# A four-layer graph network over eight graphs: the first and last rounds in orders of their own, first loads ahead of the weights, last store in halves

**Profile.** How to read it: one execution, slowest core, us unless ns; L and a number is a source line. 1 busy time by engine, 2 the same in 40 slices (tenths; PEclk the granted TensorE clock), 3 DMA queues, 4 the chain that set the end, 5 groups by cost and what they waited for, 6 DMA issues and landing times. The chain is left out here.

```text
span 1536.7 us, 46198 instructions
## 1 busy us (share of the span) xinstructions
PE 1377.7 (90%) x18202; PEld 1159.2 (75%) x18300; DVE 1262.2 (82%) x2669; ACT 1123.9 (73%) x1409; POOL 597.9 (39%) x766
## 2 busy tenths in 40 slices
PE   3978999999999999999999999999899999988572
PEld 1646878879787888879787787879788797867472
DVE  1534888898889989898898988898898988897695
ACT  2647849987698859978598757978499867956381
POOL 0212151536425442437315542436406363362123
PEclk9999999999999999999999999999999999999696
DMA  3011206031421206022331305112250404101320
GB/s 101 29 55 56 98 16 154 4 119 53 112 56 56 98 20 153 16 82 89 71 99 38 115 20 139 29 56 98 55 131 2 149 23 84 29 29 58 72 57 16
DMA packets 53788, 105.01 MB, mean 68 GB/s; under 512 B 15553, under 2 KB 32066, under 8 KB 52546
## 3 DMA queue, kind: packets, MB, share of 16 engines
q1 hardware_dynamic: 53570, 101.93, 23.9%
HBM read 37.95 MB, written 4.19 MB: 27 GB/s over the span
## 5 line engine op out<-in xcount | busy, mean ns | idle before, releaser
L825 ACT ACTIVATE arena<-Q,kbig 128x1024 fp8e4<-128x1024 f32 x480 | 512.6, 1138 | 29.3 <-PE op L2032 21.3
L1916 PE MATMUL sp<-xT,aT 128*128 128x512 f32 x512 | 256.3, 624 | 27.0 <-DVE nmax L1165 18.8
L1376 DVE TENSOR_TENSOR arena<-arena,mask 128x768 int32<-128x768 int32 (+1 forms) x288 | 252.6, 904 | 23.7 <-ACT arena L825 23.4
L591 POOL TENSOR_TENSOR MVf<-MVf,RSf 128x136 f32<-128x136 f32 (+1 forms) x80 | 56.6, 708 | 448.4 <-DVE MVf L1338 343.1
L1165 DVE CUSTOM_DVE_ANT_0 arena<-sp,arena 128x1024 f32<-128x1024 f32 x128 | 156.3, 1221 | 85.1 <-ACT arena L745 84.3
L548 POOL TENSOR_SCALAR vare<-mv 128x1 f32<-128x1 f32 x128 | 68.9, 538 | 397.7 <-DVE mv L1193 397.7
L2027 PE MATMUL op<-PCf,arena 128*128 128x102 bf16 x4096 | 204.5, 210 | 13.5 <-DVE arena L1376 13.5
L2006 PE MATMUL pj<-PCf,mask 128*128 128x136 bf16 (+1 forms) x3072 | 205.1, 227 | 12.2 <-issue 6.5
L1360 DVE TENSOR_SCALAR arena<-Q,kneg 128x1024 fp8e4<-128x1024 f32 x288 | 213.3, 796 | 0.0
L2027 PEld LDWEIGHTS op<-PCf,arena 128*128 128x128 fp8e4 x4096 | 197.8, 98 | 19.6 <-issue 14.2
L2006 PEld LDWEIGHTS pj<-PCf,mask 128*128 128x128 fp8e4 x3072 | 198.8, 98 | 18.2 <-issue 15.7
(11 more groups left out here) (132 smaller groups left out, 2012.6 us busy)
## 6 DMA issues: line engine op xcount, KB each, us to landing
Q<-QR SPq DMA_DIRECT2D x96, 512.0 KB, 5.1
adj_in<-in_adj_dram SPq DMA_DIRECT2D x64, 512.0 KB, 6.5
mask<-maskN SPq DMA_DIRECT2D x8, 1024.0 KB, 5.2
XA<-in_x_dram SPq DMA_DIRECT2D x8, 512.0 KB, 5.1
out_dram<-y_out SPq DMA_DIRECT2D x8, 512.0 KB, 4.5
mask<-maskN SPq DMA_DIRECT2D x8, 128.0 KB, 4.1
att<-in_L_gnn_a_dram SPq DMA_DIRECT2D x16, 0.1 KB, 1.5
a<-in_L_gnn_a_dram SPq DMA_DIRECT2D x8, 0.5 KB
```

The source lines that it names most:

```text
L825: act.activation(G[:, h % 2, j, :], Q[n % NQ][:, :], ACT.Relu, scale=STEEP, bias=kbig[:, j, h:h + 1], saturate=False).then_inc(s.relu_done, 1)
L1376: dve.tensor_tensor(G_bits[:, h % 2, words], G_bits[:, h % 2, words], mask_bits[:, words], ALU.bitwise_and).then_inc(s.g_ready, 1)
L1916: pe.matmul(SP[:, n * HALF:(n + 1) * HALF], aT[:, 128 * i:128 * i + 128], xT[:, n * HALF:(n + 1) * HALF], start=True, stop=False)
```

**Old kernel.**

| what | before |
|---|---|
| median of 3 runs | 1535.93 us (1534.50 to 1540.16) |
| profiled execution: its time, its span | 1538.78 us, 1536.7 us |
| TensorE matmul busy | 1377.7 us (90% of the span) |
| VectorE busy | 1262.2 us (82%) |
| ScalarE busy | 1123.9 us (73%) |
| GpSimd busy | 597.9 us (39%) |
| load of 512 KB of rows (XA), issue to landing | 5.1 us |
| load of 512 KB of edges (adj_in), issue to landing | 6.5 us |
| store of 512 KB of output, issue to landing | 4.5 us |

**Computes.**

```python
def layer01(h, adj, a):                        # layers 0 and 1, a: 4 scales
    e = leaky(einsum('kd,bid,bjd->kbij', a, h, h), 0.2)
    s = -9e15; s = where(adj == k + 1, e[k], s)  # k = 0..3
    return softmax(s) @ h
def layer2(h, adj):                            # 4 heads of 32
    xp = h @ W.T + b
    s = leaky(a_src[j] + a_dst[i], 0.2) + where((adj > 0) | eye, 0, -inf)
    return softmax(s) @ xp
def layer3(h, adj):                            # 8 heads of 16
    e = leaky(e_i + e_j, 0.2) * exp(-0.1 * (max(adj) - adj))
    return elu(softmax(where(adj == 0, -inf, e)) @ (h @ W))
for layer in (layer0, layer1, layer2, layer3):
    x = layernorm(x + layer(x, adj))
```

**Modification.** Calls with parts left out are replaced by two functions on every engine: `opening(first, second)` stands for the first two rounds and `closing(last_but_one, last)` for the last two. `together` keeps its three graphs and its parts, and its order is written anew on every engine, so the six full rounds in the middle change too. SyncE loads one scale, the first rows and the first edges, and only then the other weights. The preparation of weights moves on TensorE and VectorE behind the first graph's layer 0, in other accumulators; ScalarE does one small exponential before it waits. The last graph is normalised on VectorE, stored in two halves, and the flag's work is moved ahead of the end. The same operations are computed.

```diff
@@ sync @@
-            for k in range(4):
-                sp.dma_start(a01[:, k:k + 1], a0[k, :]...).then_inc(weights_in, 16)
...
+            def store_half(b, g, hf):
+                half = slice(4 * hf, 4 * hf + 4)
+                sp.wait_ge(s23[3].x_done, T * b + 4 * hf + 4 + CREDIT)
+                sp.dma_start(out_v[g][:, half, :], Y[:, half, :]).then_inc(out_stored if hf else half_stored, 16)
...
+            def opening(first, second):
+                first_scale()
+                load_x(*first)
+                load_edges(*first, 0)
...
+                load_edges(*first, 7)
+                weights()
+                load_edges(*second, 0)
+                load_x(*second)
...
+            def closing(last_but_one, last):
...
+                store(*last_but_one)
+                store_half(*last, 0)
+                store_half(*last, 1)
@@ every engine @@
-            together((0, 0), None, None)
-            together((1, 1), (0, 0), None)
+            opening((0, 0), (1, 1))
             together((2, 2), (1, 1), (0, 0))
             with pe.Fori(1, B - 2) as g:
                 together((g + 2, g + 2), (g + 1, g + 1), (g, g))
-            together(None, (7, 7), (6, 6))
-            together(None, None, (7, 7))
+            closing((6, 6), (7, 7))
@@ scalar @@
-            act.wait_ge(weights_in, 16 * n_weight_dmas)
+            act.activation(warm[:, :], ones[:, 0:1], ACT.Exp)
+            act.wait_ge(first_in, 16)
@@ tensor, the full round (a part) @@
-                    scores(1, *middle, 2)
-                    weighted(1, middle[0], 0)
-                    weights_turned(1, middle[0], 1)
-                    products(L3, behind[0], 2, 0)
-                    products(L3, behind[0], 2, 1)
-                    mask_products(L3, behind[0], 2)
-                    edges_turned(middle[0], 1)
-                    scores(1, *middle, 3)
+                weighted(1, middle[0], 0)
+                scores(1, *middle, 2)
+                mask_products(L3, behind[0], 2)
+                edges_turned(middle[0], 1)
+                weights_turned(1, middle[0], 1)
+                products(L3, behind[0], 2, 0)
+                products(L3, behind[0], 2, 1)
+                scores(1, *middle, 3)
@@ tensor, opening (a part) @@
+                weights_turned(0, first[0], 7)
+                turn_weights()
+                rows_turned(1, first[0], 0)
+                weighted(0, first[0], 7)
+                prepare_scores()
...
@@ tensor, closing (a part) @@
+                products(L2, last[0], 3, 1)
+                spread(0)
+                heads_turned(L3, last[0], 0)
...
@@ vector, closing (a part) @@
+                statistics(L2, last[0], 0)
+                kinds_of_edges()
...
+                statistics(L3, last[0], 1)
+                normal_rows(last[0], 0)
+                normal_rows(last[0], 1)
+                kinds_flag()
@@ vector @@
+            def normal_rows(b, hf):
+                s = s23[3]
+                if hf == 0:
+                    dve.wait_ge(out_stored, 16 * (b + CREDIT))
+                dve.wait_ge(s.rstd_ready, 2 * b + hf + 1)
+                for i in range(4 * hf, 4 * hf + 4):
+                    dve.tensor_scalar(Y[:, i, :], Zb[:, i, :], mvb[:, i, 0:1], rstdb[:, i:i + 1],
+                                      ALU.subtract, ALU.mult).then_inc(s.x_done, 1)
```

More of the change, by code:

```diff
@@ L446, in together @@
[L446 to L459, removed]
@@ L473, in together @@
[L473 to L480, removed]
+                load_x(*ahead)
+                load_edges(*ahead, 0)
+                load_query(L3, behind[0], 3)
+                load_query(L3, behind[0], 4)
+                load_edges(*ahead, 1)
@@ new lines, in together @@
+                load_edges(*ahead, 2)
+                load_query(L3, behind[0], 5)
+                load_query(L3, behind[0], 6)
+                load_edges(*ahead, 3)
+                load_query(L3, behind[0], 7)
+                copy_mask(middle[0])
+                load_edges(*ahead, 4)
+                load_edges(*ahead, 5)
+                load_query(L2, middle[0], 0)
+                load_edges(*ahead, 6)
+                load_query(L2, middle[0], 1)
+                load_query(L2, middle[0], 2)
@@ L656, in together @@
[L656 to L667, removed]
+                root(0, middle[0], 4)
@@ new lines, in together @@
+                root(0, middle[0], 5)
+                normal(0, middle[0], 4)
+                normal(0, middle[0], 5)
+                root(0, middle[0], 6)
+                normal(0, middle[0], 6)
+                root(0, middle[0], 7)
+                normal(0, middle[0], 7)
+                combine(L3, behind[0], 0)
+                root(1, middle[0], 0)
+                root(1, middle[0], 1)
+                combine(L3, behind[0], 1)
+                combine(L3, behind[0], 2)
+                root(1, middle[0], 2)
@@ new lines, in together @@
+                normal(1, middle[0], 0)
+                root(1, middle[0], 3)
+                normal(1, middle[0], 1)
+                combine(L3, behind[0], 3)
+                combine(L3, behind[0], 4)
+                combine(L3, behind[0], 5)
+                combine(L3, behind[0], 6)
+                normal(1, middle[0], 2)
+                normal(1, middle[0], 3)
+                root(1, middle[0], 4)
+                normal(1, middle[0], 4)
+                root(1, middle[0], 5)
+                root(1, middle[0], 6)
@@ new lines, in together @@
+                normal(1, middle[0], 5)
+                normal(1, middle[0], 6)
+                root(1, middle[0], 7)
+                normal(1, middle[0], 7)
+                root_half(L3, behind[0], 0)
+                root(0, ahead[0], 0)
+                normal_half(behind[0], 0)
+                root_half(L3, behind[0], 1)
+                combine(L2, middle[0], 0)
+                normal(0, ahead[0], 0)
+                normal_half(behind[0], 1)
+                combine(L2, middle[0], 1)
@@ L1003, in together @@
[L1003 to L1011 removed]
+                pt_copy(0, middle[0], 7)
+                cast(L3, behind[0], 0, 0)
+                cast(L3, behind[0], 1, 1)
+                xt(1, middle[0], 0)
@@ new lines, in together @@
+                steps(L3, *behind, 0, 0)
+                steps(L3, *behind, 0, 1)
+                cast(L3, behind[0], 1, 0)
+                steps(L3, *behind, 1, 0)
+                xt(1, middle[0], 1)
+                edges(middle[0], 0)
+                steps(L3, *behind, 1, 1)
+                lift(1, *middle, 0)
+                square(*middle, 7)
+                expo(1, *middle, 0)
+                steps(L3, *behind, 2, 0)
+                pt_copy(1, middle[0], 0)
+                lift(1, *middle, 1)
@@ new lines, in together @@
+                steps(L3, *behind, 2, 1)
+                expo(1, *middle, 1)
+                steps(L3, *behind, 3, 0)
+                lift(1, *middle, 2)
+                steps(L3, *behind, 3, 1)
+                edges(middle[0], 1)
+                pt_copy(1, middle[0], 1)
+                expo(1, *middle, 2)
+                steps(L3, *behind, 4, 0)
+                lift(1, *middle, 3)
+                steps(L3, *behind, 4, 1)
+                expo(1, *middle, 3)
+                edges(middle[0], 2)
@@ new lines, in together @@
+                pt_copy(1, middle[0], 2)
+                steps(L3, *behind, 5, 0)
+                lift(1, *middle, 4)
+                steps(L3, *behind, 5, 1)
+                pt_copy(1, middle[0], 3)
+                expo(1, *middle, 4)
+                edges(middle[0], 3)
+                steps(L3, *behind, 6, 0)
+                lift(1, *middle, 5)
+                steps(L3, *behind, 6, 1)
+                pt_copy(1, middle[0], 4)
+                edges(middle[0], 4)
+                expo(1, *middle, 5)
@@ new lines, in together @@
+                steps(L3, *behind, 7, 0)
+                lift(1, *middle, 6)
+                edges(middle[0], 5)
+                pt_copy(1, middle[0], 5)
+                steps(L3, *behind, 7, 1)
+                expo(1, *middle, 6)
+                lift(1, *middle, 7)
+                pt_copy(1, middle[0], 6)
+                edges(middle[0], 6)
+                expo(1, *middle, 7)
+                xt(0, ahead[0], 0)
+                square(*ahead, 0)
+                pt_copy(1, middle[0], 7)
@@ new lines, in together @@
+                xt(0, ahead[0], 1)
+                edges(middle[0], 7)
+                lift(0, *ahead, 0)
+                square(*ahead, 1)
+                below_zero(behind[0], 0)
+                expo(0, *ahead, 0)
+                lift(0, *ahead, 1)
+                xtb(L2, middle[0], 0)
+                below_zero(behind[0], 1)
+                xtb(L2, middle[0], 1)
+                square(*ahead, 2)
+                expo(0, *ahead, 1)
+                lift(0, *ahead, 2)
+                pt_copy(0, ahead[0], 0)
@@ new lines, in together @@
+                query_rows(L2, middle[0])
```

(196 more changed lines are left out.)

1838 lines of the change are left out of this document (1114 added, 724 removed).

**Outcome.** Faster: a run takes 1.5% less time than it did.

The changed kernel takes 1513.43 us (median; 1508.03 to 1516.43), against 1535.61 us before beside it: a ratio of 0.9848, 95% interval 0.9829 to 0.9867, or 22 us less. The profiled execution took 1512.97 us, its span is 1511.2 us; before, the span was 1536.7 us, so the two traces differ by 25.5 us.

What follows compares the result with a forecast made beforehand. The prediction took TensorE to set the pace in the middle (152.46 of 160 us busy) and costed opening and end apart. Gains 14 + 5 + 5 + 1 = 25 us from 1536 gave 1511 us, range 1486 to 1532.

Steps and rivals of the forecast that it cites:

- 14 us in the opening: Start, first graph: rows and edges issued some 17 us sooner, weight preparation moved behind layer 0; net gain about 14 us.
- 5 in the full rounds: Six full rounds in the middle, paced by TensorE: gain of 5 us, with a wide margin either way.
- 5 behind the last statistics: End: normalisation on VectorE about 3 us in place of 7.5, smaller store landing about 1 us sooner; gain 5 us.
- 1 in the last graph's layer 2: Lonely layer 2 of the last graph, a chain that another order shortens little: gain of 1 us.
- the direction: Whole kernel: faster by over 0.5%, chance 0.81; within 0.5%, 0.10; slower by over 0.5%, 0.09.
- the largest term: The opening's net gain of about 14 us, from rows and edges issued sooner and the weight preparation moved.
- the preparation's price: Opening: weight preparation takes 4.6 us in front; moved behind layer 0, 3 us of it is still charged.
- some of the 7.5 us in 160: Full rounds: TensorE is busy 152.46 of 160 us; a new order can win only the remaining 7.5, or lose more.
- the opposite risk: Six full rounds: new order makes TensorE wait 6 us more in each, 36 us, giving 1552 us; slower's chance 0.09.
- its own parts, 7.5 - 3 and 1: End: normalising takes about 3 us on VectorE in place of 7.5; the smaller store lands about 1 us sooner.

**Why the prediction was right, and where its terms were off.**

The main cause of the 22 us is the start: the kernel no longer issues and prepares all small weights before the first graph's rows. The load of the rows was issued at 1.21 us in place of 18.15, their transposes started at 5.51 us in place of 24.00, and with the weights alone put back in front the kernel took 1530.04 us in place of 1513.43. Put back one at a time, the four pieces of the change are worth 16.6 us (the weights behind the first loads), -6.0 (the new order of the full rounds), 6.5 (the last graph's normalisation and store) and 6.7 (one line of the last layer 3), 23.8 us in all.

The forecast was 1511 us in 1486 to 1532, from gains of 14 us in the opening, 5 in the full rounds, 5 behind the last statistics and 1 in the last graph's layer 2. The traces have 20.0, -2.1, 11.8 and -4.2 in the stretches that these terms fall in. Two terms were too small and two had the wrong sign; that they met within 3 us is luck, while the direction and the largest term are not.

**The opening: 14 us were forecast, 18.5 to 20 came.** The mechanism was right, and it needs both halves: loads moved ahead with the preparation left in front made the kernel 4 us slower (ratio 1.0029, 1.0017 to 1.0041), since the preparation then waited for the weights until 23.66 us. The mis-sized step is the preparation's price. The forecast took it to cost 4.6 us in front and charged 3 us of that in its new place. In front it held the first transposes up by only 1.5 us, as the run with the weights in front and the preparation deferred shows (22.46 in place of 24.00 us); most of it had run while the rows were still on their way. In the new place no cost is seen: from the first transposes of the first graph's rows to those of the second graph's it was 109.3 us before and 109.2 after. The order of that stretch is new too, so a small cost may hide behind a gain. The Trainium skill ("DMA: Bandwidth & Descriptors", "Rules for kernel authors") advises to issue a DMA early and to wait for it late. This trace agrees: the weights, issued from 31.28 us on, are first used by TensorE at 56.83 us, and it doesn't stand for them. The run with early loads alone shows that here the place of the wait counts as much as the place of the issue.

**The six full rounds: a gain of 5 us was forecast, a loss came.** The new order alone, in the kernel before, cost 6.6 us (ratio 1.0043, 1.0024 to 1.0061), and with the old order put back into the changed kernel it took 1507.38 us, 6 us less. The step that failed is that a new order would win some of the 7.5 us in 160 in which TensorE was idle. The rounds outside clock losses are nearly the same in both orders, 1050 to 1053 us for six; but once a round, while layer 3's keys are prepared, TensorE has 3 to 4 us of idle time in about 12, and in some rounds the granted clock falls there to half for some microseconds. The traces put 5.1 to 8.5 us of such losses into the six rounds of the new order, and 1.7 to 5.1 into those of the old. So the opposite risk that the prediction named, 6 us more of waiting in each full round, had the right place and sign, but the whole price was a sixth of its 36 us, and most of it was clock and not waiting. That the loss goes with the new order is shown by the timed run; that it is mostly the clock is read from eight traces and from the clock recorded for every execution (an estimated 4.1 us of some 6), and not tried by an experiment of its own. What makes the clock fall in one round and not in the next, with the same instructions, stays open.

**The seventh graph's layer 3 to the eighth's: a gain of 1 us was forecast, 4.2 us were lost.** The forecast counted 1 us for the last graph's layer 2, which lies in this stretch, and read its 22.53 us of TensorE work in 40 us from 1420 to 1460 us. That window holds only the last products of layer 2, until 1429 us, and then the start of layer 3; layer 2 itself ran from 1371 to 1436 us. It took 64.7 us before and 66.7 after. The clock has a share: what it lacked to 1 over the whole stretch adds up to 6.9 us before and 10.6 after. But TensorE waits for much of this stretch, so that sum can overstate the loss: the kernel before with nothing but its loads moved has 14.1 us of it, and took 165.6 us where before took 162.3. With the full rounds in the old order and only the first and last rounds new it took 165.0 us. So part of the 4.2 us may be spread between executions; no run takes it apart, and its cause stays open.

**The last layer 3 and the end: 5 us were forecast, 11.8 came, from another place in part.** The forecast saw only the normalisation and the store (its own parts, 7.5 - 3 and 1, make 5.5). Half of the gain, 5.8 us, lies in the last layer 3: TensorE no longer does the second group of mask products ahead of the first heads' products, so the fp8 buffers come free sooner and ScalarE doesn't stand for 5 us. With that one line put back the kernel took 1520.13 us, and the stretch from the first mask product to the last statistics 70.8 us in place of 62.5. The prediction read the change as a change of rounds and passed over the order inside the lonely last layer, where the wait of ScalarE was in the trace.

**Behind the last statistics 5 us were forecast and 6.0 came, but the half store is not the reason.** VectorE normalises in two times 1.1 us what took GpSimd two times 3.1 us. With GpSimd and the whole store put back, the stretch took 13.2 us in place of 9.0, so this part is worth 4.2 us; the other 1.8 came from the flag's early work, which the forecast left out. The store of half the size did land sooner, 2.3 us behind its issue in place of 3.2, about as forecast, but it lands 3.9 us ahead of the end and so gains nothing. What ends last is TensorE's work on the flag: it waits for the last normalised row and for the flag, loads it and branches on it. The end comes 5.9 us behind the flag's last instruction before (1530.75 to 1536.7) and 5.6 after (1505.54 to 1511.2), of which TensorE's branch takes 4.12 and 3.82. With GpSimd put back, the flag was ready 12.6 us ahead of the end and the end still came 5.7 us behind the last normalised row. An estimate from these numbers: with the flag's three instructions ahead of the normalisation the end would follow the last normalised row (1504.96 us) by 5.7 us, and gain only some 0.5 us; it was not tried.

**What to carry to other kernels.**

Look at what the first instruction of each engine waits for, and move both the loads and the wait: a load that overtakes others gains nothing while the work that uses the others still stands in front. Where one graph or tile is alone at the end, no other work covers a wait, so an order that is good for full rounds should be gone through again there, engine by engine; here one line was worth 6.7 us. In a stretch where the busiest engine is at 95%, a reshuffle has little to win, and can lose through the clock what it doesn't lose in waits; here it was better left alone.

**What the runs showed of the hardware.**

- Short idle pieces of TensorE, none over 1.75 us, one close behind another, came just before and within a fall of the granted clock to 0.50 (736 to 740 us of the changed kernel). The 16 matmuls from 738.61 us on took 3.65 us, where a group of 16 takes 1.95 us at 1.00. The Trainium skill ("TensorE: Matmul & The Clock Gate", "Part 1: The HAM clock gate") lists two levels, half and full rate. The trace agrees: 0.50 (1.2 GHz) within the fall and 1.00 (2.4 GHz) around it, and values between are stretches that hold both.
- The same instructions at the same place of a round kept the full clock in some rounds and lost it in others, in the same execution: the six rounds of the new order alone took between 173.9 and 178.9 us.
- The end of the program came 5.6 to 5.9 us behind the flag's last instruction in seven traces, and in the eighth, where the flag was ready early, 5.7 us behind the last normalised row, for which TensorE waits before it loads the flag. The longest piece of it is TensorE's branch on the flag, 3.75 to 4.45 us; the same branch took the other engines 0.05 to 0.07 us. What TensorE does in it is not shown.
